# A transformer block on one core: subtraction and norms moved between VectorE and ScalarE, weight work off GpSimd, and shorter lags in a hand-written slot schedule

## The chip, the core and the metric

One core of a Trainium2 chip runs the whole kernel. Its engines work in parallel, each on its own in-order queue: TensorE (PE, with its weight loads as PEld), VectorE (DVE), ScalarE (ACT), GpSimd (POOL), and SyncE (SP), which here only issues DMAs. The metric is device time in microseconds, the median of several executions; lower is better.

## The reference

The input `x` is 4 sequences of 512 tokens with 256 channels, in bf16. One pre-norm block is computed:

```
x = x + attention(layernorm(x))      # 16 heads of 16 channels, causal, softmax in bf16, W_qkv, b_qkv, W_out, b_out
x = x + ffn(layernorm(x))            # silu(gate) * up, then down; hidden size 704
                                     # weights are integers: W = (wq - 128) * scale, computed in f32
layernorm(x) = (x - mean) / sqrt(var + 1e-5)
```

## The kernel before

Everything stays on chip: `x_sb` holds all 16 tiles of 128 tokens. Attention is cut into **units**: one unit is 4 heads of one query tile of 128 rows, with 128, 256, 384 or 512 keys (the causal part only). There are 64 units, 16 per sequence. Each sequence has two halves of 8 units: in the first half the units alternate between 128 and 512 keys, in the second between 256 and 384 keys (`TILES`). After the units of a half, that half of the tokens (256 rows) goes through the output projection, the residual, the second norm and the feed-forward part, whose 704 hidden columns are 6 tiles (`HT`).

The order of work on every engine is one loop over **slots** n = 0, 1, 2, ... (`LAST` of them), the same on each engine, written out by hand. In slot n:

- PE makes the scores of unit n, then the steps of the `MIX` list that belong to the slot (projections, transposes, all through one PSUM bank `ps_x`), then `head_products` of unit n - `LAG_PV` (probabilities times values), then one `gate_up` tile and one `down` tile, if there are any.
- ACT copies the scores of unit n to SBUF (`scores_to_sbuf`), copies the `MIX` results out, takes the tanh of a gate tile, and the exponential of unit n - 3.
- DVE works on `new` = unit n - 2 (maximum by folds, then `subtract_max`) and `old` = unit n - 5 (sum of exponentials, reciprocal, `divide_by_sum`), interleaved with norm phases, bias additions, and `gate` and `hidden` of one feed-forward tile.
- SP issues the DMA transposes of the probabilities of unit n - 5 (`transpose_probs`), the copies of the keys into `k_alone` (`load_keys`, 8 DMAs at a time) and the stores.
- POOL clears `k_alone`, makes the masks, takes the square root of each norm (`deviation`, a power of one half), and splits the feed-forward weights: `rests` subtracts a bf16 part from the f32 weights, `scale_down` applies the scale of the down weights.

Slots of later steps are given as lags: `HALF_SLOT` says in which slot, counted from the first slot of half c (8c), the steps of that half run. `gate_up` tile t of half c runs on PE in slot 8c + `HALF_SLOT["gate"]` + t. Before, PE does it in slot g, ACT takes its tanh in slot g + 1, and DVE does `gate` and `hidden` in slot g + 2 (`LAG_GATE = 2`). `gate_up` of tile k waits until `hidden` of tile k - 2 is done, since it uses the same PSUM bank. Every such wait is on a semaphore, so an engine whose next instruction waits does nothing else.

The first norm of sequence b + 1 runs on DVE in two slots (`NORM1_SLOT`), the second norm of a half in the two slots from `HALF_SLOT["res"]`. Each norm is: statistics, rounding to bf16, adding epsilon, centring, square root on POOL, reciprocal, scaling.

Of the kernel before, what the change touches and what calls it, by code (L numbers as in the profile page):

```python
# [5 lines left out]
def preln_attention_ffn(nc, x, w_qkv, b_qk, b_v, w_out, b_out, wq_gate, wq_up, wq_down, s_gate, s_gate_rest,  # L6
# [15 lines left out]
    P = 128  # L22
# [30 lines left out]
    LAG_MAX, LAG_EXP, LAG_SUM, LAG_PV = 2, 3, 5, 7  # L53
    LAST = N + LAG_PV + 17
# [27 lines left out]
    def mix_at(n):  # L82
        return [(name, at) for slot, name, at in MIX if slot == n]
# [9 lines left out]
    with ExitStack() as ctx:  # L93
# [27 lines left out]
        mean_r = sb("mean_r", [P, NT], bf16)  # L121
        var_r = sb("var_r", [P, NT], bf16)
# [63 lines left out]
        diff_ready = sem("diff_ready")  # L186
        exp_done = sem("exp_done")
# [98 lines left out]
        @block.gpsimd  # L286
        def _(pool):
            def deviation(n_sems, k, tiles, t0):
                pool.wait_ge(n_sems["eps"], k + 1)
# [3 lines left out]
            def rests(part):
                for j, (rest, w) in enumerate(((wg_f, wg), (wu_f, wu))):
                    pool.wait_ge(w_whole, 2 * (part + 1) + j + 1)
                    pool.tensor_tensor(rest, rest, w[:, part, :, :], ALU.subtract).then_inc(w_rest, 1)

            def scale_down():
                pool.wait_ge(wd_whole, 2)
                pool.wait_ge(scales, 16 * 5)  # L300
                pool.tensor_tensor(wd[:, 0:HT - 1, :], wd[:, 0:HT - 1, :],
                                   sdown[:, :].unsqueeze(1).to_broadcast([P, HT - 1, D]), ALU.mult).then_inc(wd_ready, 1)
                pool.tensor_tensor(wd[0:HP[-1], HT - 1, :], wd[0:HP[-1], HT - 1, :], sdown[0:HP[-1], :],
                                   ALU.mult).then_inc(wd_ready, 1)
# [12 lines left out]
            for n in range(LAST):  # L317
                b, r = divmod(n, U)
                if b < B - 1 and r == NORM1_SLOT + 1:
                    deviation(n1, b + 1, QT, QT * (b + 1))  # L320
                if half_at(n, "res", 2) and half_at(n, "res", 2)[1] == 1:
                    c = half_at(n, "res", 2)[0]
                    deviation(n2, c, HQ, B * QT + HQ * c)
                if n == 1:
                    rests(0)
                if n == 4:
                    rests(1)
                if n == 8:
                    scale_down()

        @block.scalar
        def _(act):
# [74 lines left out]
            for n in range(LAST):  # L407
                if n < N:
# [12 lines left out]
        def _(dve):  # L421
# [35 lines left out]
            def first_norm(b, phase):  # L457
# [55 lines left out]
            def maximum(m, step):  # L513
# [24 lines left out]
                else:  # L538
                    nc.vector.tensor_reduce(top[:, m % U, :], E, AX.X, ALU.max).then_inc(top_done, 1)  # L539
# [44 lines left out]

            def finish(c):
# [24 lines left out]
            for n in range(LAST):  # L610
# [8 lines left out]
                if norm1 is not None:  # L619
                    first_norm(b + 1, 3 * norm1)  # L620
# [8 lines left out]
                if norm1 is not None:  # L629
                    first_norm(b + 1, 3 * norm1 + 1)  # L630
# [19 lines left out]
                if norm1 is not None:  # L650
                    first_norm(b + 1, 3 * norm1 + 2)
# [4 lines left out]
                if has_new:  # L656
# [3 lines left out]
        def _(pe):  # L660
# [120 lines left out]
            for n in range(LAST):  # L781
# [55 lines left out]
```

## Time and profile before

| | us |
|---|---|
| median of 3 runs (lowest to highest) | 380.31 (380.01 to 382.79) |
| the profiled execution | 380.05 |
| its span, first to last instruction | 378.2 |
| DVE busy | 347.0 (92%) |
| PE busy | 252.5 (67%) |
| ACT busy | 225.6 (60%) |
| POOL busy | 34.8 (9%) |

The profiled execution is 1.85 us longer than its span, and 0.3 us from the median. Rows of the profile give start and length in us, mean lengths in ns; a bracket at the end of a row is the time its engine was idle before it and what ended that. "x4" counts merged instructions.

### The profile page before, as it was taken

The page shows a single profiled execution, that of the slowest core. Times are in us where ns is not written, and L with a number is a line of the kernel's source. Part 1 is how long each engine was busy: PE and PEld are TensorE (multiplying, and loading weights), DVE is VectorE, ACT ScalarE, POOL GpSimd, SP SyncE. Part 2 cuts the span into 40 slices and gives each one's busy share as a digit, 9 for nine tenths or more (in the row PEclk, how much of TensorE's full clock was granted, in tenths as well). Part 3 has the DMA queues.
Part 4 walks back from the last instruction along what each step waited for, and adds up shares of the span by engine and source line. Part 5 has one row for each costly group of instructions (what it writes and reads, how often), then busy time and mean ns, then how long its engine had stood idle before and what let it go on. Part 6 is the DMA issues. An engine that isn't in the chain of part 4 may idle for free.

```text
span 378.2 us, 6549 instructions
## 1 busy us (share of the span) xinstructions
PE 252.5 (67%) x2048; PEld 176.9 (47%) x2064; DVE 347.0 (92%) x1620; ACT 225.6 (60%) x359; POOL 34.8 (9%) x29
## 2 busy tenths in 40 slices
PE   0553525746258697587676776897868786677996
PEld 0221213433135565365444664665546554555874
DVE  5489999999999999999999999999999999995642
ACT  1387778766377767654766763858468665621320
POOL 8125630000100000002000000000000000000000
PEclk9986556555558998878998996889669986988999
DMA  7610034543363544442343435451535155526000
GB/s 190 237 25 0 14 71 65 104 85 70 65 76 63 83 79 71 84 100 42 49 93 70 91 57 87 89 109 35 94 69 111 22 91 96 107 43 127 0 29 28
DMA packets 93155, 28.55 MB, mean 75 GB/s; under 512 B 85888, under 2 KB 92608, under 8 KB 93120
## 3 DMA queue, kind: packets, MB, share of 16 engines
q1 hardware_dynamic: 92096, 27.87, 37.8%
q10 hardware_dynamic: 1024, 0.27, 0.3%
q8 instruction: 16, 0.26, 0.3%
q14 instruction: 19, 0.16, 0.2%
HBM read 4.00 MB, written 2.10 MB: 16 GB/s over the span
## 4 chain that ended last, share of the span: by engine, by line
DVE 86%; PE 9%; DMA 2%; ACT 1%; issue 1%; POOL 1%; DVEq 0%
DVE folded_sum L554 16%; DVE probs L545 15%; DVE probs L567 15%; DVE top L539 6%; DVE fold_b L534 5%; DVE fold_c L537 4%; PE ps_f L755 4%; DVE hid L581 4%; DVE gated L575 3%; PE ps_y L768 3%; DVE xn L453 3%; DVE stats L424 3%; DVE fold_a L528 3%; DVE rtotal L560 2%; DVE fold_a L530 1%; DMA probsT<-probs 1%
## 5 line engine op out<-in xcount | busy, mean ns | idle before, releaser
L365 ACT CAST probs<-ps_s 128x512 bf16<-128x512 f32 (+1 forms) x176 | 86.1, 556 | 59.4 <-PE ps_s L726 47.1
L369 ACT ACTIVATE probs<-probs 128x512 bf16<-128x512 bf16 (+1 forms) x64 | 81.9, 1280 | 30.1 <-DVE probs L545 30.1
L723 PE MATMUL ps_s<-k_alone,q_dense 128*128 128x128 bf16 (+3 forms) x250 | 71.7, 368 | 30.4 <-ACT probs L365 29.7
L567 DVE TENSOR_SCALAR probs<-probs,rtotal 128x128 bf16<-128x128 bf16 (+3 forms) x256 | 69.4, 313 | 0.1
L554 DVE SCALAR_TENSOR_TENSOR folded_sum<-probs 128x64 bf16<-128x64 bf16 (+3 forms) x256 | 67.2, 315 | 0.0
L545 DVE TENSOR_SCALAR probs<-probs,top 128x128 bf16<-128x128 bf16 (+3 forms) x256 | 62.8, 306 | 0.1
L755 PE MATMUL ps_f<-x1T,wg 128*128 128x256 bf16 (+1 forms) x288 | 45.4, 301 | 26.1 <-DVE hid L581 25.7
L768 PE MATMUL ps_y<-wd_i,hid 128*128 128x256 f32 (+1 forms) x192 | 57.4, 428 | 0.0
L723 PEld LDWEIGHTS ps_s<-k_alone,q_dense 128*128 128x128 bf16 x256 | 28.0, 115 | 60.4 <-ACT probs L365 42.4
L740 PE MATMUL ps_o<-v_all,probsT 128*128 128x16 bf16 x640 | 26.8, 173 | 36.2 <-DMA probsT<-probs 36.2
L726 PE MATMUL ps_s<-mask,ident 128*128 128x128 bf16 x192 | 48.2, 259 | 1.1 <-issue 1.1
L755 PE MATMUL ps_f<-x1T,wu 128*128 128x256 bf16 (+1 forms) x288 | 47.0, 308 | 0.0
L740 PEld LDWEIGHTS ps_o<-v_all,probsT 128*128 128x128 bf16 x640 | 24.6, 101 | 47.5 <-DMA probsT<-probs 43.0
L755 PEld LDWEIGHTS ps_f<-x1T,wg 128*128 128x128 bf16 (+1 forms) x288 | 27.3, 107 | 33.4 <-DVE hid L581 28.4
L768 PEld LDWEIGHTS ps_y<-wd_i,hid 128*128 128x128 f32 (+1 forms) x192 | 35.9, 207 | 7.9 <-issue 4.2
L290 POOL TENSOR_TENSOR dev<-veps,half 128x2 bf16<-128x2 bf16 (+1 forms) x12 | 10.7, 889 | 308.1 <-DVE veps L438 308.1
L376 ACT ACTIVATE tanh_g<-ps_f,half_gate 128x256 f32<-128x256 f32 (+1 forms) x48 | 23.6, 492 | 25.1 <-PE ps_f L755 25.1
L755 PEld LDWEIGHTS ps_f<-x1T,wu 128*128 128x128 bf16 (+1 forms) x288 | 32.3, 112 | 6.0
L575 DVE SCALAR_TENSOR_TENSOR gated<-tanh_g,ps_f 128x256 f32<-128x256 f32 (+1 forms) x48 | 19.7, 411 | 12.7 <-ACT tanh_g L376 12.7
L539 DVE TENSOR_REDUCE top<-fold_c 128x4 bf16<-128x256 bf16 x64 | 26.2, 409 | 0.1
L726 PEld LDWEIGHTS ps_s<-mask,ident 128*128 128x128 bf16 x192 | 22.5, 117 | 3.6 <-issue 1.3
L581 DVE SCALAR_TENSOR_TENSOR hid<-gated,both,ps_f 128x256 f32<-128x256 f32 (+1 forms) x48 | 22.6, 472 | 0.4
(84 smaller groups left out, 290.7 us busy)
## 6 DMA issues: line engine op xcount, KB each, us to landing
out<-y_out SPq DMA_DIRECT2D x8, 256.0 KB, 2.8
k_alone<-k_dense SPq DMA_DIRECT2D x64, 16.0 KB, 1.8
probsT<-probs SPq DMA_TRANSPOSE x64, 3.7
x_sb<-in_x SPq DMA_DIRECT2D x1, 768.0 KB, 8.3
wg_i<-in_wq_gate SPq DMA_DIRECT2D x1, 704.0 KB, 8.4
wu_i<-in_wq_up SPq DMA_DIRECT2D x1, 704.0 KB, 8.3
wd_i<-in_wq_down SPq DMA_DIRECT2D x1, 640.0 KB, 9.1
wqkv<-in_w_qkv SPq DMA_DIRECT2D x1, 384.0 KB, 5.7
```

Of the source, the lines that this page charges most:

```text
L365: nc.scalar.copy(unit_cols(m)[:, w * i:w * (i + 1)], ps_s[:, k % RING, 0:w]).then_inc(scores_out, 1)
L369: nc.scalar.activation(unit_cols(m), unit_cols(m), ACT.Exp, scale=SCALE).then_inc(exp_done, 1)
L539: nc.vector.tensor_reduce(top[:, m % U, :], E, AX.X, ALU.max).then_inc(top_done, 1)
L545: done = nc.vector.tensor_scalar(v, v, top[:, m % U, h:h + 1], None, ALU.subtract)
L554: done = nc.vector.scalar_tensor_tensor(folded_sum[:, h, 0:w], v[:, 0:w], 1.0, v[:, w:2 * w], ALU.mult, ALU.add, accum_out=total[:, m % U, ...
L567: done = nc.vector.tensor_scalar(v, v, rtotal[:, m % U, h:h + 1], None, ALU.mult)
L581: nc.vector.scalar_tensor_tensor(hid[0:HP[t], c % 2, t, :], gated[0:HP[t], k % 2, :], both[0:HP[t], t:t + 1], gate_up_bank(c, t)[0:HP[t], ...
L723: done = nc.tensor.matmul(bank[:, w * j:w * (j + 1)], q_dense[:, b % 2, h // 8, P * qt:P * qt + P], k_alone[:, b % 2, h, 0:w], start=(qt > ...
L726: done = nc.tensor.matmul(bank[:, w * (j + 1) - P:w * (j + 1)], ident[:, :], mask[:, 0, :], start=False, stop=True)
L740: done = nc.tensor.matmul(ps_o[:, TILES[i].index(qt), f:f + HD], probsT[:, m % XQ, (qt + 1) * h + kb, :], v_all[:, QT * b + kb, f:f + HD], ...
L755: done = nc.tensor.matmul(gate_up_bank(c, t)[0:h, j, :], w[:, p // KT, p % KT, P * t:P * t + h], x1T[:, c % 2, p % KT, :], start=(p == 0), ...
L768: done = nc.tensor.matmul(ps_y[:, q, :], hid[0:h, c % 2, t, P * q:P * q + P], wd[0:h, t, :], start=(t == 0 and q == 0), stop=(t == HT - 1) ...
```

## The change

- **ScalarE takes over two kinds of DVE work.** For units with 128 keys, `subtract_max` becomes 4 activations (Identity, with the negated maximum as a per-row bias) placed directly ahead of the exponential, in the slot n = unit + 3. For the first norms of sequences 1 to 3 and the second norms of halves 0 to 6, centring (Identity with bias `minus_mean`) and scaling (Copy with a per-row scale) move to ACT. The norm of sequence 0 and that of the last half stay on DVE. DVE gets one small instruction per norm, `minus_mean`, and `deviation` now waits for `eps` counted two by two.
- **GpSimd loses the weight work.** `rests` (2 x 2 instructions of 1408 f32 columns, slots 3 and 6) and `scale_down` (1280 and 256 columns, slot 9) go to DVE, and so does the clearing of the second half of `k_alone` (4096 f32 columns), which comes directly after the first norm of sequence 0.
- **Lags are cut.** `LAG_PV` goes from 7 to 6, `LAG_GATE` from 2 to 1, the tanh of a gate tile from slot g + 1 to slot g. In absolute slots after the first slot of half c: `heads_out` 14 to 13, `OT` 15 to 14, `W` 16 to 14 (on PE now after `head_products`), `res` 17 to 15, `FT` 19 to 17, `gate` 20 to 17, `down` 23 to 20, `y` 30 to 26. `LAST` goes from 88 to 84. Some projection slots shift by one, and the first norm starts one slot later.

```diff
-    LAG_MAX, LAG_EXP, LAG_SUM, LAG_PV = 2, 3, 5, 7
-    LAST = N + LAG_PV + 17
+    LAG_MAX, LAG_EXP, LAG_SUM, LAG_PV = 2, 3, 5, 6
+    LAST = N + LAG_PV + 14
...
-    QKV_SLOT = {"XT": 2, "K0": 4, "Q0": 5, "K1": 6, "Q1": 9, "V0": 10, "V1": 12}
-    NORM1_SLOT = 0
-    HALF_SLOT = {"heads_out": LAG_PV + 7, "OT": LAG_PV + 8, "W": LAG_PV + 9, "res": LAG_PV + 10, "FT": LAG_PV + 12,
-                 "gate": LAG_PV + 13, "down": LAG_PV + 16, "y": LAG_PV + 23}
-    LAG_GATE = 2
+    QKV_SLOT = {"XT": 3, "K0": 4, "Q0": 5, "K1": 7, "Q1": 8, "V0": 10, "V1": 11}
+    NORM1_SLOT = 1
+    HALF_SLOT = {"heads_out": LAG_PV + 7, "OT": LAG_PV + 8, "W": LAG_PV + 8, "res": LAG_PV + 9, "FT": LAG_PV + 11,
+                 "gate": LAG_PV + 11, "down": LAG_PV + 14, "y": LAG_PV + 20}
+    LAG_GATE = 1
...
@@ gpsimd
-            def rests(part):
...
-            def scale_down():
...
-            pool.memset(k_alone[:, 1, :, :].rearrange("p h s -> p (h s)").bitcast(f32), 0.0).then_inc(zeroed, 1)
@@ scalar
             def exponentials(m):
-                act.wait_ge(diff_ready, m + 1)
+                if unit(m)[3] == 0:
+                    subtract_max(m)
+                    act.wait_ge(small_diff_ready, small0[m + 1])
+                else:
+                    act.wait_ge(diff_ready, m + 1 - small0[m + 1])
                 nc.scalar.activation(unit_cols(m), unit_cols(m), ACT.Exp, scale=SCALE).then_inc(exp_done, 1)
+            def norm_centre(sems, k, tiles, t0, b0, which):
+                act.wait_ge(sems["eps"], 2 * (k + 1))
+                for t in range(tiles):
+                    nc.scalar.activation(centred[:, which, t, :], x_sb[:, b0(t), :], ACT.Identity,
+                                         bias=minus_mean[:, t0 + t:t0 + t + 1]).then_inc(sems["centred"], 1)
+            def norm_scale(sems, k, tiles, t0, b0, which):
+                act.wait_ge(sems["centred"], tiles * (k + 1))
+                act.wait_ge(sems["recip"], k + 1)
...
+                    nc.scalar.activation(xn[:, b0(t), :].rearrange("p (r a) -> p r a", r=fold),
+                                         centred[:, which, t, :].rearrange("p (a r) -> p r a", r=fold), ACT.Copy,
+                                         scale=rdev[:, t0 + t:t0 + t + 1]).then_inc(sems["done"], 1)
+            def subtract_max(m):
+                act.wait_ge(top_done, m + 1)
+                for h in range(GH):
+                    v = unit_heads(m)[:, h, :]
+                    done = nc.scalar.activation(v, v, ACT.Identity, bias=minus_top[:, m % U, h:h + 1])
+                done.then_inc(small_diff_ready, 1)
...
             for n in range(LAST):
                 if n < N:
                     scores_to_sbuf(n)
+                if b < B - 1 and r == NORM1_SLOT + 2:
+                    first_norm(b + 1, norm_scale)
+                if half_at(n, "FT") and half_at(n, "FT")[0] < C - 1:
+                    second_norm(half_at(n, "FT")[0], norm_scale)
                 for name, at in mix_at(n):
                     mix_out(name, at)
-                if half_at(n - 1, "gate", HT):
-                    gate_tanh(*half_at(n - 1, "gate", HT))
                 if 0 <= n - LAG_EXP < N:
                     exponentials(n - LAG_EXP)
+                if b < B - 1 and r == NORM1_SLOT + 1:
+                    first_norm(b + 1, norm_centre)
+                if half_at(n + 1, "FT") and half_at(n + 1, "FT")[0] < C - 1:
+                    second_norm(half_at(n + 1, "FT")[0], norm_centre)
+                for name, at in mix_at(n, True):
+                    mix_out(name, at)
+                if half_at(n, "gate", HT):
+                    gate_tanh(*half_at(n, "gate", HT))
@@ vector
             for phase in range(6):
                 first_norm(0, phase)
+            nc.vector.memset(k_alone[:, 1, :, :].rearrange("p h s -> p (h s)").bitcast(f32), 0.0).then_inc(zeroed, 1)
...
                 if gu:
                     hidden(*gu)
+                if n in (3, 6):
+                    rests((n - 3) // 3)
+                if n == 9:
+                    scale_down()
...
-                if has_new:
+                if has_new and unit(new)[3] > 0:
                     subtract_max(new)
@@ tensor
                 if 0 <= n - LAG_PV < N:
                     head_products(n - LAG_PV)
+                for name, at in mix_at(n, True):
+                    mix_in(name, at)
                 if half_at(n, "gate", HT):
                     gate_up(*half_at(n, "gate", HT))
```

## Rows read from the trace of the kernel before

**Rows 1.** The page, busy time of each engine (engine, us, share, count).

```profile
PE 252.5 (67%) x2048; PEld 176.9 (47%) x2064; DVE 347.0 (92%) x1620; ACT 225.6 (60%) x359; POOL 34.8 (9%) x29
```

**Rows 2.** Who waited for whom, whole span: total us, times, longest us.

```profile
DVE gated L575 <- ACT tanh_g L376: 12.7, 9, 2.9
```

**Rows 3.** Groups of DVE instructions by form: busy us, mean ns, idle before.

```profile
L545 DVE TENSOR_SCALAR probs<-probs,top 128x128 bf16<-128x128 bf16 x64 | 14.9, 295 | 0.1
...
L453 DVE TENSOR_SCALAR xn<-centred,rdev 128x256 bf16<-128x256 bf16 x32 | 12.7, 447 | 0.3
...
L441 DVE TENSOR_SCALAR centred<-x_sb,mean_r 128x256 bf16<-128x256 bf16 x32 | 7.2, 278 | 0.0
...
L534 DVE TENSOR_TENSOR fold_b<-fold_a,probs 128x512 bf16<-128x512 bf16 x16 | 6.7, 417 | 0.0
...
L591 DVE TENSOR_TENSOR y_out<-ps_y,x_sb 128x512 f32<-128x512 f32 x8 | 5.4, 681 | 2.4 <-PE ps_y L768 2.4
```

**Rows 4.** Groups of ACT instructions by form, same columns.

```profile
L376 ACT ACTIVATE tanh_g<-ps_f,half_gate 128x256 f32<-128x256 f32 x40 | 19.8, 496 | 17.4 <-PE ps_f L755 17.4
...
L337 ACT ACT_TABLE_LOAD x1 | 1.3, 1283 | 6.8 <-issue 6.8
```

**Rows 5.** Timeline of DVE and POOL in the first 55 us: start, length.

```profile
7.32 3.51 POOL L316 MEMSET k_alone<- 128x4096 f32 x1
...
7.69 4.35 DVE L453 TENSOR_SCALAR xn<-centred,rdev 128x256 bf16<-128x256 bf16 x4
...
24.25 1.52 DVE L453 TENSOR_SCALAR xn<-centred,rdev 128x256 bf16<-128x256 bf16 x4
...
27.84 2.96 DVE L534 TENSOR_TENSOR fold_b<-fold_a 128x512 bf16<-128x512 bf16 x1
...
38.74 5.65 DVE L567 TENSOR_SCALAR probs<-probs,rtotal 128x128 bf16<-128x128 bf16 x2
...
49.42 3.94 DVE L545 TENSOR_SCALAR probs<-probs,top 128x128 bf16<-128x128 bf16 x4
```

**Rows 6.** Busy time of ACT in slots 0 to 8: stretch, length, busy, PE clock.

```profile
20.50:57.50 37.00, 30.39 (x41) 0.65 0.13 27
```

**Rows 7.** Timeline of PE in two gate slots.

```profile
211.76 0.83 PE L755 MATMUL ps_f<-x1T,wg 128*128 128x256 bf16 x6 [0.83 <-DVE hid L581]
212.43 0.82 PE L755 MATMUL ps_f<-x1T,wu 128*128 128x256 bf16 x6
...
230.55 0.59 PE L740 MATMUL ps_o<-v_all,probsT 128*128 128x16 bf16 x16 [3.01 <-DMA probsT<-probs]
231.00 1.44 PE L755 MATMUL ps_f<-x1T,wg 128*128 128x256 bf16 x6
```

**Rows 8.** Issue to landing of a transpose, 512 keys at 234.14, 384 keys at 252.41.

```profile
DMA to landing us min/median/max: 4.3/4.3/4.3
...
DMA to landing us min/median/max: 3.7/3.7/3.7
```

**Rows 9.** The chain of waits, ends of slots 8, 9; 42, 43; 50, 51.

```profile
60.65 0.65 DVE probs L545 x4
...
64.12 1.05 DVE probs L545 x4
...
225.38 0.78 DVE probs L545 x4
...
229.72 0.92 DVE probs L545 x4
...
263.52 0.65 DVE probs L545 x4
...
268.04 1.05 DVE probs L545 x4
```

**Rows 10.** Timeline of DVE in a second norm: epsilon, then the reciprocal.

```profile
335.95 0.17 DVE L438 TENSOR_SCALAR veps<-var_r 128x2 bf16<-128x2 bf16 x1
...
336.94 0.17 DVE L446 RECIPROCAL rdev<-dev 128x2 f32<-128x2 bf16 x1
```

More of the change, by code:

```diff
@@ L63, in width @@
         return P * (unit(m)[3] + 1)
+    small0 = [sum(unit(k)[3] == 0 for k in range(m)) for m in range(N + 1)]
     bank0 = [0]
@@ L80, in preln_attention_ffn, with mix_at @@
     USE = {(name, at): k for k, (_, name, at) in enumerate(MIX)}
-    def mix_at(n):
-        return [(name, at) for slot, name, at in MIX if slot == n]
+    def mix_at(n, late=False):
+        return [(name, at) for slot, name, at in MIX if slot == n and (name == "W") == late]
     def half_at(n, name, steps=1):
@@ L121, in preln_attention_ffn @@
         mean_r = sb("mean_r", [P, NT], bf16)
+        minus_mean = sb("minus_mean", [P, NT], f32)
+        minus_top = sb("minus_top", [P, U, GH], f32)
         var_r = sb("var_r", [P, NT], bf16)
@@ L186, in preln_attention_ffn @@
         diff_ready = sem("diff_ready")
+        small_diff_ready = sem("small_diff_ready")
         exp_done = sem("exp_done")
@@ L288, in deviation @@
             def deviation(n_sems, k, tiles, t0):
[L289 removed]
+                pool.wait_ge(n_sems["eps"], 2 * k + 1)
                 pool.tensor_tensor(dev[:, t0:t0 + tiles], veps[:, t0:t0 + tiles], half[:, 0:tiles],
                                    ALU.pow).then_inc(n_sems["dev"], 1)
[L293 to L304 removed]
             pool.memset(half[:, :], 0.5).then_inc(blank, 1)
@@ L367, in exponentials, with first_norm, second_norm @@
             def exponentials(m):
-                act.wait_ge(diff_ready, m + 1)
-                nc.scalar.activation(unit_cols(m), unit_cols(m), ACT.Exp, scale=SCALE).then_inc(exp_done, 1)
+                if unit(m)[3] == 0:
[3 more added lines that the diff above has]
+                    act.wait_ge(diff_ready, m + 1 - small0[m + 1])
+                nc.scalar.activation(unit_cols(m), unit_cols(m), ACT.Exp, scale=SCALE).then_inc(exp_done, 1)
+            def norm_centre(sems, k, tiles, t0, b0, which):
[6 more added lines that the diff above has]
+                act.wait_ge(sems["recip"], k + 1)
+                for t in range(tiles):
+                    fold = 1 if which else FOLD
+                    nc.scalar.activation(xn[:, b0(t), :].rearrange("p (r a) -> p r a", r=fold),
+                                         centred[:, which, t, :].rearrange("p (a r) -> p r a", r=fold), ACT.Copy,
+                                         scale=rdev[:, t0 + t:t0 + t + 1]).then_inc(sems["done"], 1)
+            def first_norm(b, step):
+                step(n1, b, QT, QT * b, lambda t: QT * b + t, 0)
+            def second_norm(c, step):
+                b, i = divmod(c, 2)
+                step(n2, c, HQ, B * QT + HQ * c, lambda t: QT * b + TILES[i][t], 1)
+            def subtract_max(m):
[4 more added lines that the diff above has]
+                done.then_inc(small_diff_ready, 1)
             def gate_tanh(c, t):
@@ L434, in norm_round, with norm_eps @@
                 nc.vector.tensor_copy(mean_r[:, t0:t0 + tiles], meanvar[:, t0:t0 + tiles, 0]).then_inc(sems["round"], 1)
-            def norm_centre(sems, k, tiles, t0, b0, which):
+            def norm_eps(sems, k, tiles, t0):
                 dve.wait_ge(sems["round"], 2 * (k + 1))
@@ L439, in norm_centre @@
                                         ALU.add).then_inc(sems["eps"], 1)
+                nc.vector.tensor_scalar(minus_mean[:, t0:t0 + tiles], mean_r[:, t0:t0 + tiles], -1.0, None,
+                                        ALU.mult).then_inc(sems["eps"], 1)
+            def norm_centre(sems, k, tiles, t0, b0, which):
                 for t in range(tiles):
@@ L583, in hidden, with rests, scale_down @@
                                                ALU.mult).then_inc(hid_ready, 1)
+            def rests(part):
+                for j, (rest, w) in enumerate(((wg_f, wg), (wu_f, wu))):
+                    dve.wait_ge(w_whole, 2 * (part + 1) + j + 1)
+                    nc.vector.tensor_tensor(rest, rest, w[:, part, :, :], ALU.subtract).then_inc(w_rest, 1)
+            def scale_down():
+                dve.wait_ge(wd_whole, 2)
+                nc.vector.tensor_tensor(wd[:, 0:HT - 1, :], wd[:, 0:HT - 1, :],
+                                        sdown[:, :].unsqueeze(1).to_broadcast([P, HT - 1, D]), ALU.mult).then_inc(wd_ready, 1)
+                nc.vector.tensor_tensor(wd[0:HP[-1], HT - 1, :], wd[0:HP[-1], HT - 1, :], sdown[0:HP[-1], :],
+                                        ALU.mult).then_inc(wd_ready, 1)
             def finish(c):
@@ L649, in _ @@
                     finish(half_at(n, "y")[0])
-                if norm1 is not None:
-                    first_norm(b + 1, 3 * norm1 + 2)
+                if norm1 == 1:
+                    first_norm(b + 1, 4)
                 if res:
```

28 lines of the change are left out of this document (15 added, 13 removed).

## The prediction

> **What bounds the kernel now.** I read the page first, then the waits, then the chain, then the timeline of single slots. The page gives DVE 347.0 of 378.2 us, PE and ACT far less [rows 1]. Where does DVE wait? For the tanh of a gate tile it waited 12.7 us in 9 times [rows 2]; the same view of 58 to 340 us alone has no such row, so all 9 lie in the tail. From 20 to 343 us DVE is the bound, without gaps, and a slot takes what its DVE instructions take. The other engines have slack only because the lags are long: a gate tile made on PE in slot g is read by DVE in slot g + 2. Two questions follow: how much DVE work goes, and whether PE, ACT and the transposes still fit under the shorter lags.
>
> **DVE work removed and added.** All subtractions of 128 keys, 16 units of 4, cost 14.9 us [rows 3]; on the chain one unit takes 0.65 [rows 9], and one took 3.94 [rows 5], a stall treated below. Centring: 26 of 32 tiles of 7.2 us, 5.9 [rows 3]. Scaling: 26 of 32 of 12.7 us, but the 4 tiles of sequence 0 that stay took 4.35 of it; a later first norm takes 1.52, so 3 x 1.52 plus 14 second-norm tiles at about 0.2 is 7.4 [rows 3, 5].
>
> Some DVE instructions are stretched exactly while POOL works: the first scaling 4.35 against 1.52 beside the clearing of `k_alone` (7.32 to 10.83), a fold 2.96 where the same form takes 0.42, two divisions of 128 columns 5.65 where two such instructions take about 0.4, the subtraction 3.94 against 0.7 [rows 3, 5]. One more fold of the same kind brings another 2.5. With weight work off POOL this goes: 2.8 at the start, 2.5 + 2.5 + 5.2 + 3.2 = 13.4 in slots 3 to 6. What DVE takes on instead: 4 subtractions of 1408 f32 columns and 1280 + 256 of scaling. An f32 instruction of 512 columns took 681 ns [rows 3]; taking 150 off as fixed leaves 1.04 ns a column, so 1.6 us each, 4 x 1.6 + 1.5 + 0.4 = 8.3 (7 to 10). The clearing has no DVE row: below, a quarter of a column rate, 1.1 us; above, 1.04 x 4096 = 4.3. It starts at 9.2, and the first bias on DVE is due at about 13.3, so it costs nothing to 0.3; I take 0.3. The Trainium skill (VectorE: DVE Perf Modes, zero memsets) says a memset takes one cycle per element whatever the type; by it 4.4 us, an estimate, the upper end. No row here shows it.
>
> **The first ten slots.** By DVE alone slots 0 to 9 would lose 13.4 - 8.3 + 4 x 0.65 + 2.4 (the norm of sequence 1: 1.52 and 0.9 [rows 3, 5]) = 10.1 us. But ACT was busy 30.4 of 37.0 us there [rows 6]. It gains 12 subtractions and 8 norm tiles. A tanh of 256 columns with a scale from a tile took 496 ns [rows 4]; a norm tile is that less some overlap, 0.42; 128 columns lie between half of it and all, I take 0.33. That is 12 x 0.33 + 8 x 0.42 = 7.3, so ACT needs 37.7 of work where all took 37.0. It starts 2.5 earlier (2.8 - 0.3). So of 10.1 + 2.5 only about 3 us come out (between -2 and 12).
>
> **Slots 10 to 64, work alone.** 12 small units x 0.65 = 7.8 gone; two first norms at 0.8 + 1.5 = 4.6; seven second norms at 0.4 + 0.4 = 5.5; `minus_mean` adds 0.1 x 9. In a second norm DVE issues epsilon at 335.95 and needs POOL's result at 336.94, 0.99 later [rows 10]; between them lay centring and `hidden`. Centring is gone and `hidden` isn't in that slot any more, so some 0.5 is waited, x 7 = 3.5. Sum: 7.8 + 4.6 + 5.5 - 0.9 - 3.5 = 13.5 us less.
>
> **The new wait.** `head_products` of unit n - 6 on PE in slot n needs what DVE divides in slot n - 1, at its end. `gate_up` comes behind it on PE, the tanh behind that, and DVE now wants the tanh at the beginning of slot n + 1, with the sum, the division and the whole rest of the slot queued behind it. Call D the start of DVE's slot n. The tanh is ready at
>
> X = -(subtraction after the division) + 0.07 issue + landing + 0.04 + `head_products` + 1.47 `gate_up` + 0.04 + 0.48 tanh.
>
> Landing is 4.3 us for 512 keys and 3.7 for 384 [rows 8]; `head_products` of 16 blocks 0.59, I take 0.55 [rows 7]; `gate_up` 211.76 to 213.25 [rows 7]; tanh 0.48 to 0.50 [rows 4]. The subtraction behind the division is 0.78 if the new unit has 256 keys [rows 9]; if it has 128, it is now zero. A slot of DVE lasts from one subtraction's end to the next's. In the halves where large units are 512 keys:
>
> First gate slot: X = 0 + 0.07 + 4.3 + 0.04 + 0.55 + 1.47 + 0.04 + 0.48 = 6.95. The slot has no gate step of its own, as slot 9: 61.30 to 65.17, 3.87 [rows 9]. DVE waits 3.1. Third: X = 6.95 - 0.78 = 6.2 against slot 43, 226.16 to 230.64, 4.48 [rows 9]: 1.7. Fifth: 6.2 against 4.2 + 0.7 of gate steps - 0.3 of a bias: 1.6. In the second, fourth and sixth the unit has 4 blocks to transpose instead of 16 and its slot still holds a subtraction of 1 us, so nothing is waited. 6.4 for a half, and there are three halves whose gate slots fall on such units: 19.
>
> In the other three halves the large unit has 384 keys: X = 0 + 0.07 + 3.7 + 0.04 + 0.45 + 1.47 + 0.04 + 0.48 = 6.25 in the third and fifth gate slot, against 4.92 (slot 51, 264.17 to 269.09 [rows 9]) and 3.9 + 0.7: 1.3 + 1.65. The first waits only where no first norm fills it (1.6, once). In two of them the third slot also holds `XT`: PE's transposes wait for ACT's 4 scalings, and the tanh stands behind ACT's copy, subtractions and exponential; that adds 1.8 (0 to 3). Sum: 3 x 2.95 + 1.6 + 3.6 = 14.
>
> So 33 us of waits on the tanh, in about 16 places, at the full clock. PE after such a wait can be at the low clock: behind an idle time of 3.01 us `gate_up`'s first half took 1.44 instead of 0.83 [rows 7], 1.2 us more for all of it, and the granted level is then 1.2 instead of 2.4 GHz. I add 5 (0 to 20). In slots 66 to 68, where DVE's own work is short, the same chain adds 5; behind the last division the lags (13, 14, 14, 15 instead of 14 to 17 slots) bring the last half forward by 2, since PE's 6 gate and down tiles then set the end as before. Tail: +3.
>
> **Sum.** -3 - 13.5 + 33 + 5 + 3 = +24.5 on the profiled execution's 380.05, 404.5. Work removed may be under-counted at the start, so I give 402.
>
> The Trainium skill (ScalarE: Activation LUTs, rules for kernel authors) tells to keep add and multiply on VectorE, up to three times faster in bf16. Here the rows agree on one instruction (128 columns, 14.9 / 64 = 0.23 against 0.33), but DVE was the bound and ACT had room [rows 1], so the rule alone would not make this slower.
>
> **Rivals.** (A) The waits are hidden: the tanh comes in time because slots get longer elsewhere or PE runs ahead. Then -3 - 13.5 - 2 = -18.5: 361. For it: DVE had no such wait in the loop before [rows 2]. Against: X is made of a data chain that no running ahead shortens, and a slot is 3.9 to 4.9 [rows 9]. Chance 0.17. (B) Half of them: each wait also gives PE and ACT time, and the early gain is whole: -12 - 13.5 + 25 = 380, within 1%. 0.08. (C) The forecast, slower: it decides from the point where X exceeds the slot, 4.5 us. 0.70, 385 to 420. (D) Identity is not in the table that Exp, Tanh and Copy share. One load of 1.283 us occurs now [rows 4]; 16 small units and 10 norms with two loads each would bring 52 x 1.28 = 67 us on ACT, half of it exposed: 435. 0.05. The Trainium skill (ScalarE: Activation LUTs, table sets) says identity is in every set; no run here shows it.
>
> The range: 372 to 420 leaves out (A) and the far end of (C) with (D), about 0.2. A measurement tells 1% (3.8 us) from no change. Faster 0.18, same 0.08, slower 0.74.
>
> **What would show it.** In the profile after: DVE's share of the span falls to about 80%; the waits list DVE `gated` behind ACT's tanh with some 35 us in 20 or more times inside the loop, 1.5 to 3 us each; PE's waits for the transposes grow and its waits for `hidden` go. DVE instructions beside POOL are no longer stretched; DVE f32 subtractions take 1.6; only one table load. ACT is 85% busy or more in slots 0 to 8. I am wrong if `gated` waits under 15 us in the loop, or if ACT's copies of the scores make DVE's maxima wait instead.

## The result, and the profile after

| | before | after |
|---|---|---|
| median, us (lowest to highest) | 380.41 (380.01 to 382.79) | 435.71 (432.8 to 437.41) |
| ratio, 95% interval | | 1.1431 [1.1348, 1.1513] |
| span of the profiled execution | 378.2 | 431.0 |

Slower, as forecast, but by 14.3% where 5.7% was said, and outside the range. The times of the experiments further down are medians of those executions that lie within 1.5% of their kernel's fastest. The page after, busy time of each engine, answers to [rows 1]:

```profile
PE 269.5 (63%) x2049; PEld 183.5 (43%) x2064; DVE 322.5 (75%) x1523; ACT 270.5 (63%) x475; POOL 16.0 (4%) x22
```

DVE has 24.5 us less work and the span is 52.8 us longer: nothing is busy for more than three quarters of it, so the time is in waits. Three sums of waits over the whole span (total us, times, longest), beside [rows 2]:

```profile
PE ps_o L801 <- DMA probsT<-probs: 77.9, 31, 5.2
ACT tanh_g L397 <- PE ps_f L816: 77.7, 33, 7.7
DVE gated L618 <- ACT tanh_g L397: 76.4, 34, 6.9
```

Three almost equal sums are one chain read at three places: PE waits for a transpose, ACT for PE's gate tile, DVE for ACT's tanh. To place them, cut the run at the last division of unit 5 (end of DVE's slot 10) and at that of unit 63 (end of slot 68). The busy times of that stretch (stretch, length, PE, PEld, DVE, ACT, POOL busy, granted clock, DMA share, GB/s), before and after:

```profile
68.85:343.35 274.50, 193.96 (x1663) 138.12 (x1675) 274.12 (x1388) 173.58 (x283) 7.94 (x9) 0.80 0.43 77
```

```profile
65.02:394.34 329.32, 214.82 (x1727) 149.96 (x1740) 262.53 (x1313) 214.45 (x382) 7.89 (x9) 0.79 0.34 66
```

and what DVE waited for in it, after:

```profile
DVE gated L618 <- ACT tanh_g L397: 60.6, 26, 5.0
DVE rdev L482 <- POOL dev L297: 3.6, 7, 0.6
DVE p_sb L532 <- ACT p_sb L332: 2.3, 3, 1.4
```

Before, DVE was idle 0.4 us there; now it is idle 66.8. This gives the balance against the prediction's terms:

| term | predicted | measured |
|---|---|---|
| up to slot 10 (68.85 to 65.02) | -3 | -3.8 |
| slots 11 to 68, DVE's work | -17 | -11.6 |
| slots 11 to 68, DVE's waits (3.5 for POOL + 33 + 5 clock + 5 in the last slots) | +46.5 | +66.4 |
| behind the last division (34.85 to 36.66) | -2 | +1.8 |
| sum | +24.5 | +52.8 |

So 20 of the 28 us missed are in the waits. One full example is the first gate slot of a half whose large units have 512 keys: slot 41 on PE, with DVE's wait for it at the head of slot 42. Timeline (start, length; in brackets the idle time before):

```profile
229.97 0.60 DVE L610 TENSOR_SCALAR probs<-probs,rtotal 128x512 bf16<-128x512 bf16 x2
...
230.65 1.92 SPq L255 DMA_TRANSPOSE probsT<-probs  x1
...
234.34 0.94 ACT L373 ACTIVATE xn<-centred,rdev 128x256 bf16<-128x256 bf16 x2
235.42 0.38 PE L758 MATMUL ps_x<-ident,xn 128*128 128x128 bf16 x4 [1.64 <-ACT xn L373]
235.65 0.55 PE L801 MATMUL ps_o<-v_all,probsT 128*128 128x16 bf16 x16
235.84 0.59 ACT L334 COPY x1T<-ps_x 128x512 bf16<-128x512 bf16 x1 [0.56 <-PE ps_x L758]
...
236.49 1.38 PE L816 MATMUL ps_f<-x1T,wg 128*128 128x256 bf16 x6 [0.29 <-ACT x1T L334]
...
237.66 1.49 PE L816 MATMUL ps_f<-x1T,wu 128*128 128x256 bf16 x6
...
239.19 0.47 ACT L397 ACTIVATE tanh_g<-ps_f,half_gate 128x256 f32<-128x256 f32 x1 [0.92 <-PE ps_f L816]
239.69 0.42 DVE L618 SCALAR_TENSOR_TENSOR gated<-tanh_g,ps_f 128x256 f32<-128x256 f32 x1 [4.99 <-ACT tanh_g L397]
```

X, from the division's end at 230.57 to the tanh's end at 239.66, is 9.1 us where 6.95 was predicted. The transpose landed at 234.94 (4.3 after its issue, as in [rows 8]). Then come three additions: 0.7, because the half's own transposes stand ahead of `head_products` on PE and wait for the second norm's scaling on ACT; 0.3 for the copy of `x1T`; and 1.2, because the gate tile took 2.66 instead of 1.47. In the third gate slot (43 on PE) the first two are absent and the last is not. PE there:

```profile
248.97 0.60 PE L801 MATMUL ps_o<-v_all,probsT 128*128 128x16 bf16 x16 [2.80 <-DMA probsT<-probs]
249.41 1.44 PE L816 MATMUL ps_f<-x1T,wg 128*128 128x256 bf16 x6
250.65 1.49 PE L816 MATMUL ps_f<-x1T,wu 128*128 128x256 bf16 x6
```

That is 2.72 for the tile, and DVE waited 2.97 where 1.7 was forecast; in the fifth slot it was 2.72 again, and 2.78 against 1.6. Of all 48 gate tiles 18 took 2.5 to 2.74 us, and 17 of these stand ahead of a wait of DVE of 1.07 us or more. (Before, 8 of 48 were as long, and DVE waited for one of them.) In 15 of the 18 each matmul has the length of the 1.2 GHz level (0.42 us for 256 columns, against 0.27 in the tiles of 1.47); the other three begin or end at the 2.4 GHz level. PE had waited 1.9 to 5.2 us, in one or two waits, shortly ahead of 16 of them. Five gate tiles (8, 12, 16, 27 and 42, counted from 0) kept the high level behind 1.9 to 2.7 us, so such a wait makes the long tile likely, not certain.

Two of the 17 waits are not the gate tile's doing. In PE's slots 19 and 35, where the scaling of a first norm (`XT`) holds ACT up, DVE waited 4.65 and 4.50 us, but the tanh started only as ACT's own exponential ended. ACT in slot 19, where the gate tile ended at 112.78:

```profile
110.85 1.27 ACT L389 ACTIVATE probs<-probs,minus_top 128x128 bf16<-128x128 bf16 x4
112.16 0.63 ACT L360 ACTIVATE probs<-probs 128x512 bf16<-128x512 bf16 x1
112.82 0.48 ACT L397 ACTIVATE tanh_g<-ps_f,half_gate 128x256 f32<-128x256 f32 x1
```

The terms on the moved work, by form (busy us, mean ns), ACT first, then DVE, against [rows 3, 4]:

```profile
L389 ACT ACTIVATE probs<-probs,minus_top 128x128 bf16<-128x128 bf16 x64 | 20.7, 409 | 0.0
L397 ACT ACTIVATE tanh_g<-ps_f,half_gate 128x256 f32<-128x256 f32 x40 | 18.9, 474 | 74.2 <-PE ps_f L816 74.2
...
L373 ACT ACTIVATE xn<-centred,rdev 128x256 bf16<-128x256 bf16 x26 | 14.7, 645 | 0.2 <-DVE rdev L482 0.2
L365 ACT ACTIVATE centred<-x_sb,minus_mean 128x256 bf16<-128x256 bf16 x26 | 11.4, 506 | 1.0 <-DVE minus_mean L472 1.0
...
L324 ACT ACT_TABLE_LOAD x1 | 1.3, 1283 | 7.0 <-issue 7.0
```

```profile
L653 DVE MEMSET k_alone<- 128x4096 f32 x1 | 3.5, 3472 | 0.8 <-issue 0.8
...
L632 DVE TENSOR_TENSOR wg_i<-wg_i,wg 128x1408 f32<-128x1408 f32 x2 | 3.2, 1622 | 0.1
...
L636 DVE TENSOR_TENSOR wd_i<-wd_i,sdown 128x1280 f32<-128x1280 f32 x1 | 1.5, 1481 | 0.0
```

One table load: rival (D) is out. The Trainium skill (ScalarE: Activation LUTs, Table sets: the hidden batching unit) says that cheap functions, identity among them, are in every set, and the one load agrees. DVE in the first 14 us shows the clearing of `k_alone` off the path, and the first scaling no longer stretched (1.52 against 4.35 in [rows 5]):

```profile
7.72 1.52 DVE L489 TENSOR_SCALAR xn<-centred,rdev 128x256 bf16<-128x256 bf16 x4
10.04 3.47 DVE L653 MEMSET k_alone<- 128x4096 f32 x1 [0.80 <-issue]
13.43 0.23 DVE L551 TENSOR_SCALAR k_dense<-k_dense,bias_qk 128x512 bf16<-128x512 bf16 x1
```

### The profile page after: what moved, and what is told of

It is laid out like the page before. It is cut to its first block, busy times and chain, and to the rows that moved or that the text cites. A ratio compares the mean times of both kernels' runs of the same rounds, so it can differ in the third digit from the quotient of the medians.

```text
span 431.0 us, 6561 instructions
## 1 busy us (share of the span) xinstructions
PE 269.5 (63%) x2049; PEld 183.5 (43%) x2064; DVE 322.5 (75%) x1523; ACT 270.5 (63%) x475; POOL 16.0 (4%) x22
## 4 chain that ended last, share of the span: by engine, by line
DVE 24%; PE 23%; ACT 20%; DMA 17%; issue 12%; SPq 2%; POOL 1%; POOLq 0%; ACTq 0%; DVEq 0%
DMA probsT<-probs 16%; PE ps_f L816 11%; DVE folded_sum L597 6%; ACT probs L352 6%; PE ps_y L829 5%; DVE probs L610 5%; ACT xn L373 3%; ACT probs L360 2%; PE ps_o L801 2%; ACT tanh_g L397 2%; SPq L249 2%; DVE gated L618 2%; ACT centred L365 2%; DVE hid L624 1%; PE ps_s L784 1%
## 5 line engine op out<-in xcount | busy, mean ns | idle before, releaser
L784 PE MATMUL ps_s<-k_alone,q_dense 128*128 128x128 bf16 (+3 forms) x253 | 72.9, 369 | 35.4 <-ACT probs L352 34.2
L610 DVE TENSOR_SCALAR probs<-probs,rtotal 128x128 bf16<-128x128 bf16 (+3 forms) x256 | 64.3, 293 | 0.1
L829 PE MATMUL ps_y<-wd_i,hid 128*128 128x256 f32 (+1 forms) x192 | 61.4, 453 | 0.0
L816 PE MATMUL ps_f<-x1T,wg 128*128 128x256 bf16 (+1 forms) x288 | 51.3, 329 | 2.2 <-ACT x1T L334 2.0
L816 PE MATMUL ps_f<-x1T,wu 128*128 128x256 bf16 (+1 forms) x288 | 51.1, 327 | 0.0
L787 PE MATMUL ps_s<-mask,ident 128*128 128x128 bf16 x192 | 48.8, 258 | 0.2
L588 DVE TENSOR_SCALAR probs<-probs,top 128x512 bf16<-128x512 bf16 (+2 forms) x192 | 47.9, 311 | 0.0
L829 PEld LDWEIGHTS ps_y<-wd_i,hid 128*128 128x128 f32 (+1 forms) x192 | 39.0, 224 | 9.1 <-issue 4.4
L816 PEld LDWEIGHTS ps_f<-x1T,wu 128*128 128x128 bf16 (+1 forms) x288 | 34.5, 120 | 8.3
L816 PEld LDWEIGHTS ps_f<-x1T,wg 128*128 128x128 bf16 (+1 forms) x288 | 29.4, 114 | 11.2 <-ACT x1T L334 2.5
L597 DVE DVE_READ_ACCUMULATOR folded_sum<-probs 128x1 bf16 x256 | 21.2, 83 | 0.0
```

The lines of the kernel that those rows point to most:

```text
L588: done = nc.vector.tensor_scalar(v, v, top[:, m % U, h:h + 1], None, ALU.subtract)
L597: done = nc.vector.scalar_tensor_tensor(folded_sum[:, h, 0:w], v[:, 0:w], 1.0, v[:, w:2 * w], ALU.mult, ALU.add, accum_out=total[:, m % U, ...
L610: done = nc.vector.tensor_scalar(v, v, rtotal[:, m % U, h:h + 1], None, ALU.mult)
L784: done = nc.tensor.matmul(bank[:, w * j:w * (j + 1)], q_dense[:, b % 2, h // 8, P * qt:P * qt + P], k_alone[:, b % 2, h, 0:w], start=(qt > ...
L787: done = nc.tensor.matmul(bank[:, w * (j + 1) - P:w * (j + 1)], ident[:, :], mask[:, 0, :], start=False, stop=True)
L816: done = nc.tensor.matmul(gate_up_bank(c, t)[0:h, j, :], w[:, p // KT, p % KT, P * t:P * t + h], x1T[:, c % 2, p % KT, :], start=(p == 0), ...
```

## The experiments

The theory going in: the lags cost all of it, and the moves of work gain what was counted. Rivals: the moves themselves load ACT's queue; the excess is PE's clock. In each run "before" stood beside at 380.4 to 380.6 us.

| run | made from | edit | us | ratio, 95% |
|---|---|---|---|---|
| e1_gate_lag2 | after | `LAG_GATE` 2 | 403.18 | 1.0585 [1.0553, 1.0618] |
| e2_gate_first | after | `gate_up` ahead of `head_products` | 404.34 | 1.0629 [1.0561, 1.0697] |
| e3_moves_only | after | all lags and half slots as before; first-norm and projection slots as after | 379.37 | 0.9964 [0.9934, 0.9994] |
| e4_lags_only | before | lags and half slots of after | 438.95 | 1.1516 [1.1439, 1.1593] |
| e5_pv7 | after | `LAG_PV` 7 | 388.4 | 1.0211 [1.0181, 1.0242] |
| e6_spare | after | each gate tile also made once ahead | 449.4 | 1.1809 [1.1745, 1.1874] |
| e7_no_norms | before | subtraction to ACT, POOL's work to DVE | 362.61 | 0.954 [0.9509, 0.957] |
| e8_pool_only | before | POOL's work to DVE | 372.75 | 0.9803 [0.9752, 0.9854] |
| e9_moves_old_slots | e3 | also `QKV_SLOT`, `NORM1_SLOT` as before | 368.25 | 0.9696 [0.9654, 0.9738] |
| e10_third_gate | after | 4 of 12 matmuls in a gate tile (leaves out two of the three bf16 parts of the weights) | 405.64 | 1.0668 [1.063, 1.0706] |
| e11_short_halves | e7 | half slots of after, relative to `LAG_PV` | 371.23 | 0.9759 [0.9724, 0.9795] |
| e12_both_lags | after | `LAG_PV` 7, `LAG_GATE` 2 | 379.36 | 0.996 [0.9917, 1.0004] |

### Lags alone, moves alone

```diff
# e3: after, with
+    LAG_MAX, LAG_EXP, LAG_SUM, LAG_PV = 2, 3, 5, 7
+    LAST = N + LAG_PV + 17
+    LAG_GATE = 2
# HALF_SLOT and the tanh's slot as before; W stays behind head_products on PE, as in after, here and in e9
# e4: before, with the lags, HALF_SLOT, LAST, the tanh's slot and W's place of after
```

> Work moved as in the change (subtraction of 128 keys and norms on ACT, no weight work on POOL), but LAG_PV, LAG_GATE, the tanh's slot, the half's slots and LAST as before. My count of DVE's work: 3 us in the first ten slots and 13 behind them, so 362 us; up to 352 if the first slots give all. Rival, ACT's load costs more than DVE gains: 380 us or more.

> The kernel before with the short lags alone (LAG_PV 6, gate, W, res, FT, down, y earlier, tanh in its own slot, LAG_GATE 1), no work moved. Theory: DVE's slots are 0.5 us longer than in the change, so the waits are a little shorter: about 50 us of them in the loop, time 425 to 440 us. Rival, the moved work on ACT makes the loss: about 380 us.

e4 came out as expected, 58.5 us above before; after against e3 gives 56.3. So the short lags and half slots lose that much with or without the moved work. e3 did not come out as expected: 1.1 us gained, not 18. In the stretch of slots 11 to 68 of e3, DVE's work did fall by 15.8, close to the 17 counted, but the stretch is no shorter:

```profile
64.74:340.09 275.35, 184.44 (x1666) 134.30 (x1678) 258.35 (x1306) 208.70 (x378) 6.82 (x9) 0.85 0.42 77
```

e3's timeline shows one of the places. The scalings for a first and a second norm meet in one slot of ACT (`XT` in slot 35, `FT` of a half in slot 16 + 19); PE's transposes, and behind them the scores and ACT's exponential, come late, and DVE waits 3.7 and 3.3 us in that slot and the next. This meeting is e3's own: before has `XT` one slot earlier, and after has `FT` two slots earlier. So e3 is not a clean measure of the moves; e9, below, is nearer to one, and after is 67.5 us above it. ACT, then PE, then DVE's waits from 20 to 350 us:

```profile
184.99 3.50 ACT L373 ACTIVATE xn<-centred,rdev 128x256 bf16<-128x256 bf16 x6
```

```profile
188.63 0.58 PE L758 MATMUL ps_x<-ident,xn 128*128 128x128 bf16 x4 [4.47 <-ACT xn L373]
```

```profile
DVE folded_sum L597 <- ACT probs L360: 11.8, 3, 5.6
DVE gated L618 <- ACT tanh_g L397: 10.7, 5, 3.3
```

### Which lag

```diff
# e1                                  # e5                       # e12: both
-    LAG_GATE = 1                     -    ... LAG_PV = 2, 3, 5, 6
+    LAG_GATE = 2                     +    ... LAG_PV = 2, 3, 5, 7
# e2, on PE in each slot
+                if half_at(n, "gate", HT):
+                    gate_up(*half_at(n, "gate", HT))
                 if 0 <= n - LAG_PV < N:
                     head_products(n - LAG_PV)
```

> The changed kernel with one number put back: DVE takes gate and hidden two slots after gate_up again (LAG_GATE = 2), all else as changed. Theory of the short lag: the 55.8 us that DVE waits for the tanh in the loop, and most of the 20 us in the tail, were the loss; they fall under 10 us and the time comes to 355 to 370 us. Rival, ACT is overloaded by the moved work: the waits go over to DVE's sums and maxima, and the time stays above 400 us. Rival, PE's own wait for the transposes under LAG_PV = 6 is the loss: above 400 us too, with PE late and DVE waiting for scores.

> The changed kernel with gate_up placed ahead of head_products in PE's slot; the lags stay short. Theory: the tanh is late because gate_up stands behind products that wait for a transpose; ahead of them it starts 3 to 5 us earlier, DVE's waits for the tanh fall from 76 us to under 20 and the time to 365 to 385 us. Rival, ACT is late by its own load: the tanh stands behind an exponential on ACT anyway, the waits stay above 50 us and the time above 415 us.

> The changed kernel with LAG_PV = 7, which also moves every step of a half one slot later; LAG_GATE stays 1. Theory: the products in front of gate_up then need what DVE divided two slots ago, so PE does not wait for the transpose and the tanh comes a transpose earlier; the waits of DVE for the tanh fall from 76 us to 15 to 35 and the time to 390 to 405 us. Rival, one slot is too short for gate_up and tanh whatever stands ahead of them: over 420 us.

> The changed kernel with LAG_PV = 7 and LAG_GATE = 2; the other slots of a half stay as short as in the changed kernel relative to LAG_PV. Theory 1 (the two lags are the whole loss; what is left is the norms' queueing on ScalarE): 372 to 380 us, as with all slots as before (379.4). Rival (the shorter slots from the output projection to the second norm cost by themselves, the norm's chain ACT to POOL to DVE to ACT to PE has two slots less): 385 to 390 us, little better than with LAG_PV = 7 alone (388.4).

Either lag given back takes the wait for the tanh apart: `LAG_PV` alone 47.3 us, `LAG_GATE` alone 32.5, both 56.3. They don't add up, since either breaks the same chain, transpose to gate tile to tanh. e12 lands on e3 (379.36 and 379.37), but not by the same waits: from 20 to 350 us DVE's longest sum is 10.9 us for the output projection in e12, and 11.8 us for ACT's exponential in e3. e5 came out as its theory had it, a little under the 390 it named. e1 and e2 were both expected too low. With `LAG_PV` still 6, PE keeps waiting for the transposes (48.8 us in e1 and 51.5 in e2, from 20 to 350 us), and what stands behind it is late instead of the tanh: in e1 the output projection (`W` is behind `head_products` too) and the down product. In e2 47.4 us of waits for the tanh stay in the whole span; in the first gate slot of a half the tile still waits for that half's transposes and the copy of `x1T`. e1, DVE's waits from 20 to 350 us:

```profile
DVE p_sb L532 <- ACT p_sb L332: 15.7, 7, 3.6
DVE y_out L647 <- PE ps_y L829: 11.5, 5, 3.2
DVE gated L618 <- ACT tanh_g L397: 6.5, 2, 3.9
```

In e5 the tanh waits fall from 49.9 us (after, 20 to 350 us) to:

```profile
DVE gated L618 <- ACT tanh_g L397: 18.3, 11, 6.3
```

### The clock's share

```diff
# e6, on PE in each slot: the same 12 matmuls once more, signalling nothing
+                if half_at(n, "gate", HT):
+                    gate_up(*half_at(n, "gate", HT), spare=True)
                 if 0 <= n - LAG_PV < N:
                     head_products(n - LAG_PV)
# e10, in gate_up
-                    for p in range(PARTS * KT):
+                    for p in range(KT):
```

> The changed kernel, and in each gate slot the 12 matmuls of gate_up are made once more ahead of head_products, in the time in which PE waits for the transpose; the result is thrown away. Theory of the clock: the idle PE gets the low clock (gate_up 2.72 instead of 1.47 us behind most waits); kept busy it gets the high one, each wait shrinks by up to 1.25 us, 48 of them in all and about 18 on the path: 412 to 425 us. Rival, the clock doesn't matter, the data chain does: 433 to 440 us. If the spare work itself is late: above 440 us.

> The changed kernel with 4 instead of 12 matmuls in each gate tile: of the three bf16 parts of the gate and up weights only the first is multiplied, so the computation leaves the two correction parts out. Theory 1 (some 18 gate tiles stand in the chain that VectorE waits for, and run at the low level of the clock, 2.7 us each, 8/12 of which goes): 18 x 1.8 = 33 us less, 400 to 406 us. Rival (the same tiles count at the full clock, 1.47 us each, and the excess over the prediction is elsewhere): 18 x 0.98 = 18 us less, 415 to 420 us. Should VectorE be the bound again in part, less than either comes out.

e6 is inconclusive. Most real tiles became short, 1.64 us in the slot shown, but the spare one ahead took 2.74, stood itself behind a late operand and made everything behind it later. PE in slot 41:

```profile
243.05 1.46 PE L816 MATMUL ps_f<-x1T,wg 128*128 128x256 bf16 x6 [0.68 <-ACT x1T L334]
244.30 1.49 PE L816 MATMUL ps_f<-x1T,wu 128*128 128x256 bf16 x6
245.58 0.62 PE L801 MATMUL ps_o<-v_all,probsT 128*128 128x16 bf16 x16
246.06 0.99 PE L816 MATMUL ps_f<-x1T,wg 128*128 128x256 bf16 x6
246.88 0.82 PE L816 MATMUL ps_f<-x1T,wu 128*128 128x256 bf16 x6
```

e10 took 30.1 us less than after, where low-clock tiles were to give 33 and full-clock ones 18. A third of a tile took 1.0 us behind such a wait:

```profile
254.24 0.59 PE L801 MATMUL ps_o<-v_all,probsT 128*128 128x16 bf16 x16 [5.01 <-DMA probsT<-probs]
254.69 0.59 PE L816 MATMUL ps_f<-x1T,wg 128*128 128x256 bf16 x2
255.07 0.63 PE L816 MATMUL ps_f<-x1T,wu 128*128 128x256 bf16 x2
```

That speaks for the low clock, but it doesn't count the tiles. Tile by tile, DVE's waits for the tanh fell by 25.0 us behind the 18 long tiles and by 4.6 behind the other 30; behind the two of slots 19 and 35 they did not fall (4.65 to 4.64, 4.50 to 4.50). That leaves 15 long tiles on the path. At 1.25 us each, and no more than the wait itself for two of 1.10 and 1.07 us, the low level cost up to about 18 us, an estimate, and not 5.

### Which move gains, which loses

```diff
# e9: e3, with
+    QKV_SLOT = {"XT": 2, "K0": 4, "Q0": 5, "K1": 6, "Q1": 9, "V0": 10, "V1": 12}
+    NORM1_SLOT = 0
# e7 and e8, on DVE (before, without POOL's rests, scale_down and second memset)
+            nc.vector.memset(k_alone[:, 1, :, :]...)
+                if n in (3, 6):
+                    rests((n - 3) // 3)
+                if n == 9:
+                    scale_down()
# e7 also, on ACT, as in after
+                if unit(m)[3] == 0:
+                    subtract_max(m)
```

> The kernel before with one change: GpSimd's weight work and its second clearing of k_alone on VectorE, in the places of the changed kernel. By the prediction's terms VectorE gets rid of 2.8 us of stretched work at the start and 13.4 us in slots 3 to 6 and takes on 8.3 + 0.3 us; ScalarE, busy 30.4 of 37.0 us there, lets only part of it through. Theory 1 (the moved work is worth what was counted, and the subtraction gives the rest of the 18 us of the kernel with both): 370 to 373 us. Rival (the stretching beside GpSimd was hidden behind ScalarE, and all 18 us come from the subtraction): 379 to 381 us.

> The kernel before with two of the moves: the subtraction of 128 keys on ACT, no weight work on POOL (subtractions and scaling on DVE, and the clearing of k_alone). Norms stay on DVE, all slots and lags as before. By DVE's own work: 2.5 us at the start, 13.4 - 8.3 in slots 3 to 9, 16 x 0.65 for the subtractions, 18 us in all: 362 us. If ACT limits the first ten slots as I counted for the change: 369 us. Rival, ACT's lateness eats all of it: 378 us or more.

> All moves of work, lags and slots as before, also the projection's slots and NORM1_SLOT = 0 (the run with the moves alone had XT in slot 3, where FT of a half falls too under the long lag, and DVE waited 3.7 and 3.3 us behind it). Theory: that meeting of two norms on ACT was the loss, 17 us of waits: now 362 to 368 us. Rival, the norms on ACT are late wherever they stand: 375 to 380 us.

| step | us | predicted (DVE's count) |
|---|---|---|
| before to e8: POOL's work to DVE | -7.6 | 2.8 - 0.3 + 13.4 - 8.3 = 7.6 less |
| e8 to e7: subtraction to ACT | -10.1 | 16 x 0.65 = 10.4 less |
| e7 to e9: norms to ACT (and `W` behind `head_products`) | +5.6 | 2.4 + 4.6 + 5.5 - 0.9 - 3.5 = 8.1 less |
| e9 to e3: `XT`, the first norm and `K1` a slot later, `Q1` and `V1` a slot earlier | +11.1 | not priced |

The first two moves gave what was counted, to within 0.3 us, which is closer than such differences are measured (e8 alone is known to about 2 us). The norms turned a counted gain into a loss, and e9 came out at the upper end of its 362 to 368. Most of the loss is at the start: unit 5's last division ends at 59.05 in e7 and at 64.62 in e9. ACT is busy for 35.5 of the 37.0 us from 20.5 on; the norm of sequence 1 puts 4.45 us of centring and scaling ahead of the copies of scores, and DVE's maxima wait. e9, ACT, then DVE:

```profile
23.89 1.73 ACT L365 ACTIVATE centred<-x_sb,minus_mean 128x256 bf16<-128x256 bf16 x4
...
28.50 2.72 ACT L373 ACTIVATE xn<-centred,rdev 128x256 bf16<-128x256 bf16 x4
```

```profile
35.41 0.69 DVE L568 TENSOR_TENSOR fold_a<-probs 128x1024 bf16<-128x1024 bf16 x1 [2.85 <-ACT probs L352]
```

From slot 11 on, DVE works 8.2 us less in e9 than in e7 but the stretch is 2.9 longer; 8.1 us of its waits are for the tanh, 0.8 for the output projection, so `W`'s place is a small part at most. e7's row, then e9's:

```profile
59.05:325.98 266.93, 189.58 (x1669) 135.58 (x1680) 266.41 (x1340) 189.69 (x336) 9.20 (x9) 0.83 0.45 80
```

```profile
64.62:334.44 269.82, 187.13 (x1667) 136.94 (x1680) 258.18 (x1305) 209.42 (x380) 7.35 (x9) 0.85 0.41 79
```

e7 has DVE idle for 0.5 us in 267 and is the fastest kernel here, 4.6% under before.

### Short slots behind a half, on the good kernel

```diff
+    LAST = N + LAG_PV + 14
+    HALF_SLOT = {"heads_out": LAG_PV + 7, "OT": LAG_PV + 8, "W": LAG_PV + 8, "res": LAG_PV + 9, "FT": LAG_PV + 11,
+                 "gate": LAG_PV + 11, "down": LAG_PV + 14, "y": LAG_PV + 20}
# from e7; W behind head_products on PE, as in after
```

> The kernel that beat both so far (subtraction of 128 keys on ScalarE, no weight work on GpSimd, norms on VectorE, LAG_PV = 7, LAG_GATE = 2; 362.6 us) with the shorter slots behind a half: W, res, FT, gate, down and y at LAG_PV + 8, 9, 11, 11, 14, 20 and the loop three slots shorter. Theory 1 (with the two lags kept, the short slots fit, and the tail behind the last division gets shorter by 1 to 3 us): 359 to 363 us. Rival (the second norm, whose chain now has less time, is late and TensorE's transposes for the feed-forward part make the scores late): 368 to 375 us.

The rival's time held: 8.6 us over e7, none of it won back in the tail (36.3 us from the last division to the end of the span, against 34.4). In slots 11 to 68 DVE's idle time goes from 0.5 to 5.9 us, most of it (4.4) waiting for the output projection and not, as the rival had it, for late scores. With the moved norms e12 and e3 show no such cost, but they differ in where the two norms meet as well, so the 8.6 us holds for e7 alone. `W`'s place behind `head_products` came with the short slots and was not run apart.

## Why the prediction was wrong

**Right.** The bound and the new chain: DVE waits for the tanh, in the places and the alternation of slots that were worked out. DVE's share fell to 75% (about 80% forecast), `gated` waits 26 times in slots 11 to 68 (20 or more), though up to 5.0 us each and not 3, PE's waits for `hid` are down to one of 0.2. Landing, `head_products` and tanh had their forecast lengths. The wait for POOL in the second norms is 3.6 us in 7 (3.5 forecast), the start gains 3.8 (3), the f32 subtractions take 1.62 (1.6), POOL's stretching went. That ACT's load holds the start back was right in kind: without the norms on ACT the last division of unit 5 comes 8.4 us (e8) and 9.8 us (e7) earlier than before. That the 3 fits so well is partly luck, since the norm tiles were sized too small. The clearing took 3.47 us, inside 1.1 to 4.3, and DVE's first bias was ready 0.3 us before its end, so it costs some tenths at most. The Trainium skill (VectorE: DVE Perf Modes, Zero memsets can be issued as uint32) says one cycle per element, by which the prediction's estimate was 4.4; the 3.47 measured is below it and decides. Rivals (A), (B) and (D) are out; that (D) named 435 us is chance, as its table loads did not occur.

**Wrong, first: the step "I add 5 (0 to 20)" for PE's clock.** This is the largest single miss. X was built with a gate tile of 1.47, although [rows 7] already had the tile behind a wait for a transpose at the low level. The new chain makes PE wait just ahead of the gate tile, so the long tile belonged in X itself: 15 places by 1.25 us is up to about 18 by the count of the trace, e10 agrees in size, and so do the single waits (1.7 forecast, 2.97 measured; 1.6 and 2.78). It was known as an end of the range and entered as an afterthought.

**Wrong, second: X of the first gate slot** left out that the half's own transposes and the copy of `x1T` lie between the landing and the gate tile, 1.0 us in slot 41. With the long tile this makes the 9 `gated` waits in the first, third and fifth gate slots of the three halves with 512 keys 29.9 us instead of 19. In the other three halves they are 22 instead of 14, and 3 of these 8 are the term for `XT`: slots 19 and 35 waited 4.65 and 4.50 where 1.3 + 1.8 was forecast.

**Wrong, third: what the moved work is worth.** The changed kernel's DVE work in slots 11 to 68 fell by 11.6, not 17, but with long lags it fell by 15.8: the count was nearly right. Of the 4 us between them 3.4 are work that the shorter lags bring ahead of the last division, `gated` and `hid` of three more gate tiles and one more `y_out`; behind it DVE's work fell from 15.4 (e3) to 12.4. Not right was ACT's side, sized from the wrong row: the norm tile was taken as 0.42 and is 0.506 for centring, and for scaling 0.49 to 0.56, or 0.77 to 0.83 in the first norms, which read every 16th column. The forecast held ACT's room in the page's share (60%) for room in its queue: a norm ahead of the score copies is a delay to PE and DVE whatever the share. e7 to e9 shows +5.6 where 8.1 less was counted.

**Wrong, fourth: the tail.** DVE waits 2.75 and 4.83 us at the heads of slots 66 and 68, 7.6 instead of 5, and the part behind the last division is 1.8 longer, not 2 shorter, though DVE has 2.9 us less to do in it; a single wait for the tanh there takes 6.94. Whether the lags made it longer isn't shown: e3 and e8, with the half slots as before, have 37.1 and 36.9 us there.

By the medians: 380.41 - 12.16 (moves in the old slots, e9) + 11.11 (shorter half slots, the tanh's slot, and the shifted first-norm and projection slots, e12 against e9) + 56.35 (the two lags, after against e12) = 435.71. The prediction had -16.5 for the moves and +41 for all the rest, where 67.5 was measured.

## What to carry to other kernels

A lag in a hand-written slot schedule is a budget: add up the whole chain between two uses by the same engine, with PE's work behind a wait at the length that such work has in the trace, and compare with one slot. Between engines, a move is worth the bound engine's count only if the other's queue has a gap at that spot; a busy share of 60% doesn't say so. Test lags and moves apart, and look whether the kernel in between has a collision that neither end has, as e3 had. Here a 4.6% gain lay inside a change that lost 14.3%.

## What the runs showed of the hardware

Scaling 256 bf16 columns on ACT took 0.49 to 0.56 us where they lie side by side and 0.77 to 0.83 where every 16th is read (after); centring took 506 ns on the mean. On DVE the means over both readings are 358 and 277 (e11). The 128-column subtraction is 409 ns an instruction on ACT and 4 of them 1.27 us back to back, against 0.65 seen on DVE. A memset of 4096 f32 columns took 3.47 us on DVE, as on POOL (3.51, [rows 5]). A gate tile took 2.72 us at the 1.2 GHz level and 1.47 at the 2.4 GHz level; 18 of 48 were long in after, 8 of 48 before. In e6 the spare tile, behind a wait, took 2.74 and the same work right behind it 1.64.
